# Where VectorE splits the experts' weights, and which banks the last expert fills

## The edit

The split of `w1` becomes four pieces of two experts each, at three later places of half a's tail. The last expert's outputs for the two sequences go to banks 7 and 6 (two of those that take the hidden products) instead of bank 4, each with its own signal, and the result is stored by sequence instead of by half. The copy of the last cross attention's accumulators (`save_po(3, 1)`) stands one stage earlier in VectorE's order.

```diff
-        BESIDE_PE, SHIFT_DVE, SAVE_DVE, BESIDE_DVE = len(TAIL_PE), 9, 10, 23
+        BESIDE_PE, SHIFT_DVE, SAVE_DVE, BESIDE_DVE = len(TAIL_PE), 9, 10, 22
...
+        def expert_bank(e, b):
+            return HID_BANKS[3 - b] if e == E - 1 else OUT
...
             for a in range(2):
-                sp.wait_ge(expert_used[a], E)
-                sp.dma_start(out_d[:, HB * a:HB * a + HB, :], y1[:, HB * a:HB * a + HB, :]).then_inc(stored, 16)
-            sp.wait_ge(stored, 32)
+                for b in range(HB):
+                    sp.wait_ge(expert_used[a], E + b)
+                    sp.dma_start(out_d[:, HB * a + b, :], y1[:, HB * a + b, :]).then_inc(stored, 16)
+            sp.wait_ge(stored, B * 16)
...
                         if a == 1 and e < 2 and c == 0:
-                            act.wait_ge(expert_out[0], E)
+                            act.wait_ge(expert_out[0], E + 1)
...
+                def split_w1(first, n):
+
+                    of_experts = slice(first, first + n)
+                    dve.wait_ge(in_w1, 16)
+                    link(dve.tensor_copy(w1hi[:, of_experts, :], w1[:, of_experts, :]))
+                    dve.tensor_tensor(w1lo[:, of_experts, :], w1[:, of_experts, :],
+                                      w1hi[:, of_experts, :].bitcast(F32), ALU.subtract).then_inc(w1_split, n)
...
                 yield
+                save_attention(0)
+                yield
+                save_attention(1)
+                yield
+                normalise(a, 1)
                 if a == 0:
-
-                    dve.wait_ge(in_w1, 16)
-                    link(dve.tensor_copy(w1hi[:, :, :], w1[:, :, :]))
-                    dve.tensor_tensor(w1lo[:, :, :], w1[:, :, :], w1hi[:, :, :].bitcast(F32),
-                                      ALU.subtract).then_inc(w1_split, 1)
-                save_attention(0)
-                yield
-                save_attention(1)
-                yield
-                normalise(a, 1)
+                    split_w1(0, 2)
+                    split_w1(2, 2)
                 yield
...
                 save_T(a, 2, "w_ffn")
+                if a == 0:
+                    split_w1(4, 2)
                 yield
...
                 link(dve.tensor_tensor(xa, xa, ya, ALU.add))
+                if a == 0:
+                    split_w1(6, 2)
                 yield
...
-                    dve.wait_ge(expert_out[a], e + 1)
                     for b in range(HB):
-                        s_ = HB * a + b
-                        last = dve.scalar_tensor_tensor(out=y1[:, s_, :], in0=ps[:, OUT, bass.ts(b, D)],
+                        s_, out = HB * a + b, expert_bank(e, b)
+                        dve.wait_ge(expert_out[a], e + 1 + (b if e == E - 1 else 0))
+                        last = dve.scalar_tensor_tensor(out=y1[:, s_, :], in0=ps[:, out, bass.ts(b, D)],
...
-                    last.then_inc(expert_used[a], 1)
+                        if b == HB - 1 or e == E - 1:
+                            last.then_inc(expert_used[a], 1)
...
                             pe.wait_ge(hid_ready[0], FC * (E - 1) + c + 1)
+                            if c == 2:
+                                pe.wait_ge(expert_used[0], E + 1)
...
-                pe.wait_ge(w1_split, 1)
+                pe.wait_ge(w1_split, E)
...
-                    if e >= 1:
+                    if 1 <= e < E - 1:
                         pe.wait_ge(expert_used[a], e)
-                    elif a == 1:
-                        pe.wait_ge(expert_used[0], E)
                     for b in range(HB):
                         for c in range(FC):
-                            last = mm(ps[:, OUT, bass.ts(b, D)], hid[:, e % 2, c, bass.ts(b, T)], w2[:, e, c, :],
+                            last = mm(ps[:, expert_bank(e, b), bass.ts(b, D)], hid[:, e % 2, c, bass.ts(b, T)], w2[:, e, c, :],
                                       start=(c == 0), stop=(c == FC - 1))
-                        if b == HB - 1:
+                        if b == HB - 1 or e == E - 1:
                             last.then_inc(expert_out[a], 1)
```

More of the change, by code:

```diff
@@ L915, in tail @@
                 yield
-                if a == 0:
-                    dve.wait_ge(in_w1, 16)
-                    link(dve.tensor_copy(w1hi[:, :, :], w1[:, :, :]))
-                    dve.tensor_tensor(w1lo[:, :, :], w1[:, :, :], w1hi[:, :, :].bitcast(F32),
-                                      ALU.subtract).then_inc(w1_split, 1)
                 save_attention(0)
```

## What the kernel has to compute

```python
x = x + _L0_xattn_ref(_layernorm(x), ctx_768, ...)        # 16 heads, 2048 keys
x = x + _L0_attn_ref(_layernorm(x), ...)                  # min_gru, causal attention, glu_ffn
h = _layernorm(x)
g = softmax(h @ Wr); top2_w, top2_idx = top_k(g, 2); top2_w = top2_w / sum(top2_w)
hid = relu(einsum('bsh,ehf->bsef', h, W1))                # W1: 8 x 128 x 512
expert_out = einsum('bsef,efh->bseh', hid, W2)            # W2: 8 x 512 x 128
x = x + sum(take_along_axis(expert_out, top2_idx) * top2_w)
```

## Baseline

| what | before |
|---|---|
| time, median of 3 runs (lowest to highest) | 290.09 us (288.91 to 291.67) |
| the profiled execution: its own time, its span | 286.1 us, 284.1 us |
| TensorE matmul busy | 257.2 us (91%) |
| ScalarE busy | 174.6 us (61%) |
| VectorE busy | 123.4 us (43%) |
| GpSimd busy | 41.0 us (14%) |
| chain that ended last | TensorE 69%, ScalarE 9%, VectorE 9%, issue 6%, GpSimd 4% |

### One profiled run, no edit

One profiled execution on the slowest core, in us unless ns is written; L12 is line 12 of the kernel. 1 busy time (PEld: TensorE's weight loads), 2 busy tenths in 40 slices (PEclk: granted clock), 3 DMA queues, 4 the chain that ended last, 5 costly groups with the idle time before them and its releaser, 6 DMA issues.

```text
span 284.1 us, 8258 instructions
## 1 busy us (share of the span) xinstructions
PE 257.2 (91%) x3555; PEld 194.1 (68%) x3555; DVE 123.4 (43%) x343; ACT 174.6 (61%) x248; POOL 41.0 (14%) x70
## 2 busy tenths in 40 slices
PE   7888999989999989999998499997898899979994
PEld 2455865765678668668675367776798558969994
DVE  5796255203722003783337402343776315673211
ACT  6467567896686985767988288775343453305550
POOL 5511002312000030010012730000101340000000
PEclk9999899999999999999999799999999999999999
DMA  7369984997089300009979000000000000000000
GB/s 210 83 107 206 253 185 145 164 203 196 2 157 206 87 2 2 2 3 188 209 230 411 12 2 2 2 2 2 0 1 2 1 2 2 0 18 2 0 2 18
DMA packets 4653, 23.63 MB, mean 83 GB/s; under 512 B 1315, under 2 KB 1924, under 8 KB 2500
## 3 DMA queue, kind: packets, MB, share of 16 engines
q1 hardware_dynamic: 4212, 22.83, 33.8%
q10 hardware_dynamic: 402, 0.23, 0.3%
HBM read 9.17 MB, written 0.26 MB: 33 GB/s over the span
## 4 chain that ended last, share of the span: by engine, by line
PE 69%; ACT 9%; DVE 9%; issue 6%; POOL 4%; DMA 1%; DVEq 0%; ACTq 0%; POOLq 0%
PE ps L1113 17%; PE ps L1099 13%; PE ps L1379 9%; ACT probs L533 8%; PE ps L1050 6%; PE ps L1043 5%; PE ps L1326 3%; POOL e_a L487 3%; PE ps L1357 2%; PE ps L1285 2%; PE ps L1358 2%; PE ps L1359 2%; PE ps L1333 1%; PE ps L1298 1%; DVE y L999 1%
## 5 line engine op out<-in xcount | busy, mean ns | idle before, releaser
L533 ACT ACTIVATE probs<-ps 128x1024 f32<-128x1024 f32 x128 | 122.9, 1025 | 41.8 <-PE ps L1099 41.8
L1113 PE MATMUL ps<-probs,vx 128*9 128x128 f32 x2048 | 69.5, 278 | 1.0 <-ACT probs L533 1.0
L1113 PEld LDWEIGHTS ps<-probs,vx 128*9 128x9 f32 x2048 | 50.8, 92 | 17.3 <-issue 7.0
L1099 PE MATMUL ps<-qx,kx 64*128 64x256 f32 x512 | 54.2, 318 | 6.9 <-ACT probs L533 6.9
L1099 PEld LDWEIGHTS ps<-qx,kx 64*128 64x128 f32 x512 | 36.5, 189 | 26.0 <-ACT probs L533 17.2
L1379 PE MATMUL ps<-w,hid 128*128 128x128 f32 x256 | 32.6, 277 | 2.3 <-DVE y L999 2.2
L588 ACT ACTIVATE hid<-ps 128x256 f32<-128x256 f32 x64 | 22.7, 384 | 18.9 <-PE ps L1359 18.9
L1379 PEld LDWEIGHTS ps<-w,hid 128*128 128x128 f32 x256 | 30.4, 192 | 4.0 <-issue 3.9
L1357 PE MATMUL ps<-tThi,w1hi 128*128 128x256 f32 x64 | 19.7, 307 | 1.0 <-ACT hid L588 0.4
L999 DVE SCALAR_TENSOR_TENSOR y<-ps,gates,y 128x128 f32<-128x128 f32 x32 | 9.7, 346 | 24.1 <-PE ps L1379 24.1
L694 DVE COPY vx<-ps 128x512 f32<-128x512 f32 x12 | 8.3, 692 | 26.2 <-PE ps L1050 26.2
(11 more groups left out here) (223 smaller groups left out, 272.6 us busy)
## 6 DMA issues: line engine op xcount, KB each, us to landing
kx<-khi SPq DMA_DIRECT2D x32, 256.0 KB, 5.2
kx<-klo SPq DMA_DIRECT2D x16, 256.0 KB, 5.2
w<-in_w SPq DMA_DIRECT2D x2, 2048.0 KB, 10.7
ctxT<-in_ctx SPq DMA_DIRECT2D x3, 768.0 KB, 8.1
kx<-kx SPq DMA_DIRECT2D x1, 1024.0 KB, 10.4
wa<-in_wa SPq DMA_DIRECT2D x1, 960.0 KB, 9.7
ctxT<-in_ctx SPq DMA_DIRECT2D x2, 384.0 KB, 5.4
xb<-in_x SPq DMA_DIRECT2D x1, 256.0 KB, 3.2
```

Of the source, the lines that this page charges most:

```text
L533: nc.scalar.activation(probs[:, m % NBUF_P, :].rearrange("p (a n) -> p a n", a=2), score_buf(m), ACT.Exp).then_inc(probs_ready, 1)
L1099: last = mm(ps[:, 2 * (m % 2) + half, bass.ts(n, PT)], kx[rows, par, g, k:k + P], qx[rows, par, g, 0:PT], start=True, stop=True)
L1113: last = mm(ps[32 * i:32 * i + VW, PO + par, bass.ts(g, T)], vx[:, par, 2 * t + n, GH * g + i, :], probs[:, m % NBUF_P, bass.ts(i // 2 * 4 ...
```

## On the chip

Change in run time: -2.8%.

The changed kernel took 280.61 us (median of 6 runs), the kernel before 288.98 us (median of 6 too: the three runs known ahead of the prediction and three more). The ratio is 0.9716, 95% interval 0.9647 to 0.9785: 2.8% faster. Runs over 1.5% above the fastest of their kernel are left out of the ratios, and one of 467.06 us beside the last experiments is left out of the ranges given there.

A forecast was written before the change was run, and what follows sets the result against it. TensorE was taken to set the pace, except where it waits. The terms 4.7 + 0.9 + 1.2 = 6.8 us off 290.1 gave 283.3, with a little for the clock 283.0 us, range 281.0 to 285.0.

The forecast's parts named there:

- The selects' wait: Half a's causal attention: two GpSimd selects under VectorE's split fall from 5.90 to 1.23 us, 4.7 us off the chain.
- The four moved pieces of the split: About 1.8 us each: two fit VectorE's idle 4.30 us, two stand before waits on TensorE; none counted on the path.
- The copy one stage earlier: End of the cross attention: half of TensorE's 1.83 us wait for the accumulators' copy saved, estimated at 0.9 us.
- The last expert: Program's end: no 0.86 us wait for expert 6's sums, half of 0.61 us of last sums hidden; together 1.2 us.
- The release at half a's last expert: A smaller release at half a's last expert, counted as nothing.
- The rival: Half a's selects stay at 5.90 us, pieces delay the addition some 3 us: 291 us; no separate chance given.
- 0.3 us more for the clock: A little more from a clock that no longer dips after the selects' wait, taking 283.3 to 283.0 us.

The follow-up runs named there:

- the last experiments: The kernel before run again unchanged, 287.58 and 288.87 us, beside the kernel before with only the last accumulators' copy one stage earlier, 287.04 us.

## Looking back

### Why the time fell below the forecast

The main cause of the gain is one wait. VectorE split all eight experts' weights in two long instructions, and a GpSimd select of the causal attention issued during the second, a subtraction of 4.73 us, ended only when that had ended: 4.81 us instead of 0.63. TensorE idled 3.59 us for it and then ran for a part of the next 8 us at its lower clock (mean granted clock 0.79). With the split moved alone, the stretch from the causal query heads to the addition behind the attention went from 27.96 to 23.67 us; with it put back into the changed kernel, from 23.15 to 27.69, the slow select again at 4.81 us. With the split left in its place and only cut in four, the stretch was 23.62 us, so the length of the one instruction is what cost the time.

Point by point:

- The selects' wait was forecast at 4.7 us, from two slow selects of 5.90 us against 1.23. It came to 4.82 us between the traces before and after, and to 4.3 with the split moved alone. The size was right, the composition was not: one select was slow (4.81 us, the other 1.08), TensorE waited 3.59 us, and about 1.3 us was the lower clock behind the wait (1.93 us for products that take 1.06, 1.23 for those that take 0.74). That clock loss was forecast as a small extra on top; it is part of the term.
- The four moved pieces of the split were counted as free. They were: of VectorE's 4.30 us of idle time ahead of the addition behind the attention 0.44 is left. The place has no room for the whole, for the same split in one piece there cost 3.1 us, about half of it by TensorE's clock, which fell behind the wait.
- The copy one stage earlier was forecast at 0.9 us: 0.85 in the changed kernel, and 0.92 with that edit alone. What the forecast did not have is a loss behind it: in the changed kernel the clock falls there, to a mean of 0.79 over 8 us, and the stretch to the first expert's sum takes 1.49 us longer, so in these traces the part as a whole cost 0.6 us.
- The last expert was forecast at 1.2 us and gave 1.43, and the store by sequence 0.14 more. The release at half a's last expert was counted as nothing; the stretch it lies in, up to half b's expert 6, gave 0.26.
- The rival, that the selects are slow for another reason and the pieces then cost 3 us, is out: the selects' time followed the split in every trace, also where the loads moved 304 GB/s beside them.

The step that failed is the one from the parts to the time: "6.8 us of 290.1", 0.3 us more for the clock, and a range of 2 us to either side. The time fell 2.4 us below 283.0. Of that, 1.1 us is the base: 290.1 was the median of three runs, and six give 288.98. From that base the same 7.1 us would have led to 281.9, inside the range. The unchanged kernel ran from 285.67 to 293.96 us in this study, with the clock it was granted, so 2 us to either side was too narrow for a base known from three runs.

The other 1.3 us is a gain of 8.4 us where 7.1 was forecast, and the parts do not explain it. They come to 7.55 us in the traces, but the loss of 1.49 us behind the copy has to be taken off, which leaves 6.1, 1 us less than forecast. So 2.3 us of the measured gain, an estimate as the difference of 8.4 and 6.1, are not in the places where the change acts. The granted clock of the timed runs points to where they come from: the kernel before had 0.976 in later runs near its median (288.87, 289.28 and 289.52 us) and 0.988 in its first trace (286.1 us), the changed kernel 0.982 to 0.988 in the runs near its own (280.46 to 280.72 us). The forecast allowed 0.3 us for the clock. Where in the kernel before those lower stretches lie no trace shows, so whether the change removes them or chance spread them stays open; the interval, a gain of 6.2 to 10.2 us (288.98 us times 1 less 0.9785 and 1 less 0.9647), does not tell 7.1 from 8.4. That the forecast gain came so near the measured one is in part luck, as the loss it did not have and the clock it put too low go against each other. In the traced pair the spans differ by only 4.5 us, as the changed kernel's trace lost 1.56 us ahead of the change and 1.49 us behind the copy to the clock.

The Trainium skill, "SBUF — State Buffer", section "Who interferes with whom", says that a VectorE instruction with two SBUF inputs contends with a GpSimd instruction that reads SBUF, and that whoever issues first keeps the shared ports for the whole instruction while the other fully blocks. The traces agree: 4.81 us beside a subtraction of 4.73, and at most 1.61 beside four of 1.23 to 1.47. By the same section a cast can contend too; the traces agree, as a cast beside a select took 1.12 us instead of 0.69.

### What to carry to other kernels

When a GpSimd instruction's longest time is many times its median, look for a long VectorE instruction on SBUF operands that ends just before it does. Cut that instruction before you move it: here the stretch from the causal query heads to the addition behind the attention took 27.96 us before, 23.62 with four pieces at the old place, 23.15 and 23.67 with four pieces moved, and 25.70 with one piece moved. Fill an idle gap of VectorE by its measured length, and read a gain from stretches between instructions that both traces share, since the whole time of this kernel moves by several us with the granted clock. For the same reason, take the base of a forecast from more than three runs, or give it the spread of the runs.

### What the runs showed of the hardware that was not expected

TensorE's clock fell in a place that the wait ahead of it does not explain. After the idle 3.59 us in half a's attention (3.34 to 3.60 in the others) it fell in all four traces that have that wait. After the wait for the accumulators' copy it stayed up in five traces, with 1.77 to 1.83 us of idle time and, in the two that have the sooner copy and the slow select, with 0.91 us of it. But it fell in the changed kernel with 0.90 us: the timeline of TensorE there shows products at 0.55 and 0.41 us that take 0.32 and 0.29 us at 202.44.

```profile
199.11 0.55 PE L1373 MATMUL ps<-tThi,w1hi 128*128 128x256 f32 x1 [0.36 <-DVE gates L978]
199.46 0.41 PE L1374 MATMUL ps<-tTlo,w1hi 128*128 128x256 f32 x1
...
202.44 0.32 PE L1373 MATMUL ps<-tThi,w1hi 128*128 128x256 f32 x1
202.59 0.29 PE L1374 MATMUL ps<-tTlo,w1hi 128*128 128x256 f32 x1
```

It cost 1.5 us there and in both other traces that join the sooner copy to selects free of the long wait (9.13 and 9.14 us for the stretch where the other five have 7.6). In such runs the changed kernel gives back more than the 0.9 us of its sooner copy. It also fell, to 0.50, behind a wait of 1.12 us in the feed-forward of half a, in the changed kernel with its split in one piece at the new place. What decides it was not tried, and stays open.

The Trainium skill, "TensorE: Matmul & The Clock Gate", section "What's actually happening", says that the clock has the two levels 1.2 and 2.4 GHz and follows how busy the engine has been recently. The wait of 3.59 us agrees with that; the fall after 0.90 us, with none after 1.83, is not explained by the last wait's length, and no run here shows what else it was.
